# The lower part of the first hidden layer is subtracted from an f32 copy in PSUM

### What is the reference?

```python
emb = emb_tables[arange(26)[None, :], categorical_input]     # 2048 rows x 26 tables x 90
x = concatenate([emb.reshape(2048, -1), numerical_input], axis=1)          # 2048 x 2353
h = _bn(relu(x @ w1.T + b1), g1, be1)                                      # 1024 wide
h = _bn(relu(h @ w2.T + b2), g2, be2)                                      # 512 wide
h = h @ w3.T + b3                                                          # 256 wide
xc = x
for i in range(3):
    s = xc @ cross_alphas[i]
    xc = xc * s[:, None] + cross_bias[i] + xc
z = _bn(concatenate([xc, h], axis=1), bn_g, bn_b)    # _bn takes mean and variance over the rows
return sigmoid(z @ wf.T + bf)
```

### What does the change do?

The subtraction's second input lies in PSUM.

For tiles 0 to 13 ScalarE, behind `upper_h`, copies the f16 upper part as f32 into the two `tp` banks (`park_h`), and `lower_h` becomes two instructions of 128x512 that take `hf` from SBUF and the upper part from PSUM. Tiles 14 and 15 keep the single instruction. The semaphore `s_hlo` counts two for each tile, and TensorE waits for it before it writes `tp` again.

```diff
@@ -229,6 +229,7 @@
         s_dots = sem("s_dots")
         s_rownum, s_bcast, s_spread = sem("s_rownum"), sem("s_bcast"), sem("s_spread")
         s_ystep, s_yused = sem("s_ystep"), sem("s_yused")
+        s_park = sem("s_park")
         s_acc = sem("s_acc")
         s_h1 = sem("s_h1")
         s_hscale, s_hhi, s_hlo = sem("s_hscale"), sem("s_hhi"), sem("s_hlo")
@@ -313,7 +314,7 @@
                 sp.dma_start(x_spill[t * PT:(t + 1) * PT, :], nat[:, s, 0:D]).then_inc(s_spill[s], 16)
 
             def h_out(t):
-                sp.wait_ge(s_hlo, t + 1)
+                sp.wait_ge(s_hlo, 2 * (t + 1))
                 sp.dma_start(h_spill[t, :, :], hp[t % 2].rearrange("p s m r -> p (s m r)")).then_inc(s_hout[t % 2], 16)
 
             def h_in(j):
@@ -418,7 +419,7 @@
                     act.wait_ge(s_acc, M1 * t + m + 1 if t else TB * (m // TB + 1))
                     if m == 0 and t >= 2:
 
-                        act.wait_ge(s_hlo, t - 1)
+                        act.wait_ge(s_hlo, 2 * (t - 1))
                     nc.scalar.activation(hf[t % 2][:, m, :], acc_bank(t, m), ACT.Relu,
                                          bias=b1[:, m:m + 1], scale=iv_h[:, p, j:j + 1]).then_inc(s_h1, 1)
 
@@ -433,6 +434,14 @@
                     act.wait_ge(s_hout[t % 2], 16 * (t // 2))
                 nc.scalar.activation(hp[t % 2][:, 0, :, :], hf[t % 2], ACT.Copy,
                                      scale=sc_h[:, t:t + 1]).then_inc(s_hhi, 1)
+
+            def park_h(t):
+
+                act.wait_ge(s_lo, GROUPS * (t + 2))
+                act.wait_ge(s_hhi, t + 1)
+                for q in range(2):
+                    nc.scalar.copy(tp[q][:, :].rearrange("p (m r) -> p m r", m=TB),
+                                   hp[t % 2][:, 0, TB * q:TB * (q + 1), :]).then_inc(s_park, 1)
 
             def spread_rows(c):
                 act.wait_ge(s_bcast, c + 1)
@@ -471,7 +480,10 @@
                 sum_squares_h(t - 1)
                 relu_h1(t, [0])
                 upper_h(t - 1)
-                relu_h1(t, [1, 2])
+                relu_h1(t, [1])
+                if t < TILES - 1:
+                    park_h(t - 1)
+                relu_h1(t, [2])
                 if t % 2:
                     spread_rows(t // 2)
                 relu_h1(t, [3, 4])
@@ -521,7 +533,7 @@
 
             def upper_h2(j, m):
                 if m == 0 and j == 1:
-                    act.wait_ge(s_hlo, TILES)
+                    act.wait_ge(s_hlo, 2 * TILES)
                     for q in range(2):
                         act.wait_ge(s_hout[q], 16 * (TILES // 2))
                 if m == 0 and j == N2 - 1:
@@ -674,9 +686,17 @@
                 dve.sem_inc(s_hscale, 1)
 
             def lower_h(t):
-                dve.wait_ge(s_hhi, t + 1)
-                v.scalar_tensor_tensor(out=hp[t % 2][:, 1, :, :], in0=hf[t % 2], scalar=sc_h[:, t:t + 1],
-                                       in1=hp[t % 2][:, 0, :, :], op0=ALU.mult, op1=ALU.subtract).then_inc(s_hlo, 1)
+                if t < TILES - 2:
+                    for q in range(2):
+                        m = slice(TB * q, TB * (q + 1))
+                        dve.wait_ge(s_park, 2 * t + q + 1)
+                        v.scalar_tensor_tensor(out=hp[t % 2][:, 1, m, :], in0=hf[t % 2][:, m, :], scalar=sc_h[:, t:t + 1],
+                                               in1=tp[q][:, :].rearrange("p (m r) -> p m r", m=TB),
+                                               op0=ALU.mult, op1=ALU.subtract).then_inc(s_hlo, 1)
+                else:
+                    dve.wait_ge(s_hhi, t + 1)
+                    v.scalar_tensor_tensor(out=hp[t % 2][:, 1, :, :], in0=hf[t % 2], scalar=sc_h[:, t:t + 1],
+                                           in1=hp[t % 2][:, 0, :, :], op0=ALU.mult, op1=ALU.subtract).then_inc(s_hlo, 2)
 
             def h1_statistics(t, some):
                 for m in some:
@@ -1108,6 +1128,9 @@
                     pe.wait_ge(s_num[s], 16 * (t // SLOTS + 1))
                 if t:
                     pe.wait_ge(s_lo, GROUPS * t + g - 1)
+                if t >= 2 and g == 0:
+
+                    pe.wait_ge(s_hlo, 2 * (t - 1))
                 for k in range(width(g)):
                     last = nc.tensor.transpose(tp_bank(t, g)[:, k * PT:(k + 1) * PT],
                                                nat[:, s, (GK * g + k) * PT:(GK * g + k + 1) * PT], ident)
@@ -1232,6 +1255,8 @@
                     last.then_inc(s_acc2, 1)
 
             pe.wait_ge(s_h1in[0], 16)
+
+            pe.wait_ge(s_hlo, 2 * (TILES - 2))
             for k in range(EARLY):
                 pe.wait_ge(s_w2l, k + 1)
                 for m in range(M2):
```

### What did one profiled run look like?

How to read it: one execution, slowest core, us unless ns; L and a number is a source line. 1 busy time by engine, 2 the same in 40 slices (tenths; PEclk the granted TensorE clock), 3 DMA queues, 4 the chain that set the end, 5 groups by cost and what they waited for, 6 DMA issues and landing times.

```text
span 741.4 us, 20997 instructions
## 1 busy us (share of the span) xinstructions
PE 628.9 (85%) x9088; PEld 561.7 (76%) x9088; DVE 568.9 (77%) x1528; ACT 258.4 (35%) x458; POOL 437.5 (59%) x437
## 2 busy tenths in 40 slices
PE   0059699999989989897989898899969899989967
PEld 0059599999989879897989898899969854454437
DVE  5878367987888696687779785967876869997791
ACT  0085533233333414331432424143313235344320
POOL 5777777777777777777777777777730003232100
PEclk9999799999999999998999999989989999999975
DMA  8953544535354545545353533433350067125240
GB/s 311 405 116 39 103 89 82 128 42 130 40 128 66 104 66 104 117 51 128 42 130 39 130 65 38 65 38 66 40 162 2 30 261 268 66 89 237 70 192 1
DMA packets 25053, 79.33 MB, mean 107 GB/s; under 512 B 9840, under 2 KB 10240, under 8 KB 21120
## 3 DMA queue, kind: packets, MB, share of 16 engines
q0 software_dynamic: 13312, 19.20, 23.9%
q1 hardware_dynamic: 11648, 58.80, 20.4%
HBM read 55.11 MB, written 22.85 MB: 105 GB/s over the span
## 4 chain that ended last, share of the span: by engine, by line
POOL 56%; issue 18%; DVE 12%; PE 10%; ACT 2%; DMA 1%; SPq 0%; DVEq 0%; POOLq 0%; ACTq 0%
POOL nat L378 56%; DVE yb L741 2%; PE tiny L1322 2%; PE acc L1084 2%; PE acc L1085 1%; PE acc L1086 1%; DVE arena L937 1%; DMA nat<-table,index 1%; DVE yb L728 1%; DVE y_stats L747 1%; DVE yb L734 1%; PE tp L1086 1%; PE tp L1084 1%; PE tp L1085 1%; DVE w_raw L937 1%
## 5 line engine op out<-in xcount | busy, mean ns | idle before, releaser
L378 POOL DMA_INDIRECT nat<-table,index x416 | 413.4, 994 | 132.0 <-issue 126.5
L1084 PE MATMUL acc<-xT_sb,arena 128*128 128x128 f16 x2304 | 410.7, 222 | 10.0 <-ACT arena L422 6.4
L1085 PE MATMUL acc<-xT_sb,arena 128*128 128x128 f16 x2304 | 410.3, 222 | 0.0
L1086 PE MATMUL acc<-xT_sb,arena 128*128 128x128 f16 x2304 | 410.0, 222 | 0.0
L1084 PEld LDWEIGHTS acc<-xT_sb,arena 128*128 128x128 f16 x2304 | 231.4, 100 | 12.1 <-ACT arena L422 7.7
L1085 PEld LDWEIGHTS acc<-xT_sb,arena 128*128 128x128 f16 x2304 | 229.6, 100 | 1.7
L1086 PEld LDWEIGHTS acc<-xT_sb,arena 128*128 128x128 f16 x2304 | 229.5, 100 | 0.0
L741 DVE SCALAR_TENSOR_TENSOR yb<-spread,vec_sb,yb 128x256 f32<-128x256 f32 x304 | 122.7, 483 | 0.0
L422 ACT ACTIVATE arena<-acc,vec_sb,iv_h 128x128 f32<-128x128 f32 x128 | 56.5, 453 | 131.8 <-PE acc L1156 131.8
L386 POOL TENSOR_TENSOR arena<-arena 128x512 f16<-128x512 f32 x16 | 23.5, 1470 | 128.9 <-ACT arena L530 128.9
L1112 PE MATMUL tp<-const_sb,nat 128*128 128x128 f32 x293 | 54.1, 315 | 45.2 <-DMA nat<-table,index 29.1
(11 more groups left out here) (272 smaller groups left out, 849.7 us busy)
## 6 DMA issues: line engine op xcount, KB each, us to landing
x_spill<-nat SPq DMA_DIRECT2D x12, 1176.5 KB, 5.6
arena<-w1t SPq DMA_DIRECT2D x4, 2048.0 KB, 18.2
h_spill<-arena SPq DMA_DIRECT2D x16, 512.0 KB, 3.1
nat<-table,index POOLq DMA_INDIRECT x416
arena<-h_spill SPq DMA_DIRECT2D x3, 2048.0 KB, 8.0
w_raw<-x_spill SPq DMA_DIRECT2D x4, 1176.5 KB, 5.2
nat<-x_spill SPq DMA_DIRECT2D x4, 1176.5 KB, 5.3
arena<-x_spill SPq DMA_DIRECT2D x4, 1176.5 KB, 5.4
```

What stands on the lines that cost most here:

```text
L378: nc.gpsimd.indirect_dma_start(nat[:, s, f * E:(f + 1) * E], None, table_rows, bass.IndirectOffsetOnAxis(ap=index[:, t, f:f + 1], axis=0), ...
L1084: mm(out, w(0), x(0), start=first, stop=False)
L1085: mm(out, w(0), x(1), start=False, stop=False)
L1086: return mm(out, w(1), x(0), start=False, stop=last)
```

### How fast was the old version?

| | |
|---|---|
| time, median of 3 runs | 745.43 us (744.35 to 747.13) |
| the profiled execution | 743.19 us, its span 741.4 us |
| TensorE matmul, busy | 628.9 us, 85% of the span |
| VectorE, busy | 568.9 us, 77% |
| GpSimd, busy | 437.5 us, 59% |
| ScalarE, busy | 258.4 us, 35% |
| granted TensorE clock, mean | 0.947 |

### Did it help?

New time over old: 0.9829, so faster.

The changed kernel takes 731.87 us (729.6 to 732.2, four runs) against 744.89 us for the kernel before on the same chip: a ratio of 0.9829, 95% interval 0.9807 to 0.9851, so 13.0 us less. The profiled execution took 729.6 us, its span 727.8 us.

The account below looks back on a forecast made before the run. The prediction took GpSimd's gathers to bound the kernel. Fourteen subtractions at 0.85 us give 12 us, the copies and halves fitting into waits and slack: 745.4 - 12 = 733.4 us; it forecast 733.5 us, range 729 to 740.

Parts of the forecast that it names:

- The gathers bound the kernel, and a shorter gather stage shortens it one for one: GpSimd's gathers hold 56% of the chain of waits; TensorE, waiting 25.3 us for rows, and VectorE, 77% busy, can follow.
- The stretch is the price of two SBUF inputs: Gathers beside VectorE's subtraction with both inputs in SBUF take 2.00 us against 0.94; 22 us of stretch in 416 gathers.
- One subtraction is worth about 0.85 us, fourteen are worth 12: Fourteen subtractions lose their second SBUF input during the gathers: estimated 0.8 us each, summed as 14 x 0.85, 12 us.
- The two halves only cost, 2 us inside VectorE's slack: VectorE's two halves of a subtraction may take 1.4 us instead of 1.27, 2 us in all, inside its slack.
- ScalarE's copies fit into its waits: Two PSUM copies a tile on ScalarE, about 0.6 us each, 17 us in all, sit where it waits 109.0 us.
- The slower side, a stretch that stays because of the f32 read or the SBUF write: Gathers stay stretched while ScalarE's copies delay relu and TensorE by about 0.3 us a tile: 750 us; slower 0.04.

### Why was the prediction right, and which of its terms was not?

The main cause is that VectorE holds up GpSimd's gathers less, which set the time of the first 547 of 741 us. The 416 gathers take 400.0 us instead of 413.4, 13.4 us less, and the kernel takes 731.87 us instead of 744.89. The fourteen changed subtractions held gathers for 7.4 us before and for nothing after; another 6.1 us came from instructions that were not changed, the additions of the cross network, which meet the gathers at other moments after the change.

- **The gathers bound the kernel, and a shorter gather stage shortens it one for one: right.** The last gather ends 14.0 us earlier (546.6 to 532.6) and the span is 13.6 us shorter. TensorE's wait for gathered rows fell from 25.3 to 12.7 us, but its wait for VectorE's lower part of the turned tile rose from 12.2 to 17.6. Up to the end of the first layer its idle time fell by 7.8 us, and its matmuls took 5.3 us less, at a mean granted clock of 0.97 instead of 0.96. The prediction named the waits alone. With the change in the first seven tiles alone the gathers took 8.8 us less and the kernel 9.7 us less, though TensorE hardly waits for gathers so early.
- **The stretch is the price of two SBUF inputs: right.** With the copies, the waits and the halves kept and only the second input back in SBUF, the kernel took 739.6 us; with the copy in f32 but in SBUF, 738.1 us. With one long subtraction of 1.27 us that reads PSUM, no gather was held by it. The prediction had one gather of 0.94 us to go by; in the trace after, fourteen gathers start under the fourteen subtractions and none is held. The Trainium skill, page "SBUF — State Buffer", section "Who interferes with whom", says that a VectorE instruction with two SBUF inputs contends with a GpSimd instruction that reads SBUF. By that rule, the traces agree: 2.00 against 0.94 us over a subtraction with both inputs in SBUF, 0.95 over one with an input in PSUM.
- **One subtraction is worth about 0.85 us, fourteen are worth 12: the total came out near, the term was mis-sized.** The prediction took the stretch to grow with the overlap; its working gives 0.80 us for one subtraction, and the sum took 0.85 (with 0.80 it is 11.2 us). In the traces a gather is held only if the instruction has begun by about the gather's start and still runs 0.13 us after it, and then to that instruction's end. Ten of the fourteen subtractions held one, for 7.4 us in all, 0.53 us for each of the fourteen; the other four started 0.06 to 0.07 us behind a gather and let it pass. With the additions replaced in both kernels by instructions with one SBUF input (which makes the results wrong), the change was worth 8.1 us (731.93 to 723.83). That the time came out at 731.87 us where 733.5 was forecast is luck in part. The other 5 to 6 us came from code that the change leaves alone and that the prediction did not name: the additions of the cross network held gathers for 11.7 us before and 5.6 us after, because they start at another moment against the gathers. With one subtraction from both banks, 0.13 us shorter, they held them for 9.8 us and the kernel took 734.35 us; with two tiny instructions put in behind every second subtraction, to shift them back, 5.5 us and 731.6 us.
- **The two halves only cost, 2 us inside VectorE's slack: half right.** The pair takes 1.40 us instead of 1.27 and VectorE has room for it. But with both inputs in SBUF the halves alone, and nothing else of the change, brought the kernel to 737.75 us from 744.59: a gather can get in between two instructions. That gain is not added to the one of PSUM: an instruction that holds nothing need not be cut.
- **ScalarE's copies fit into its waits: right.** The 28 copies take 0.583 us each, 15.4 us in all, and TensorE's wait for relus is 3.2 us before and after.
- **The slower side, a stretch that stays because of the f32 read or the SBUF write: did not happen.** The subtraction still reads f32 from SBUF and writes f16 to SBUF, and no gather is stretched over it.

### What carries over to other kernels?

Where GpSimd's indirect gathers set the time, look at what VectorE runs beside the long ones: every long instruction with two SBUF inputs can hold one, and one input in PSUM, or several short instructions in place of a long one, ends or shortens the hold. Count the holds by which of the two starts first, and by whether the instruction still runs 0.13 us after the gather's start, not by overlap, and expect the holds of other instructions to shift with any small change on VectorE: a part of a measured gain can be such a shift, and a gain in two places need not be the sum of its parts.

### What was not expected of the hardware?

- A gather that is held by an instruction with two SBUF inputs ends 0.80 to 0.82 us after the end of that instruction, for the additions of 0.7 us and for the subtractions of 1.27. An instruction that starts 0.06 us behind the gather does not hold it, though it runs beside it for the rest of its time. With starts from 0.07 us ahead of the gather to 0.02 us behind it, both outcomes were seen. Several in a row sometimes hold it through all of them (2.75 us before, over a subtraction and two additions, the gather from 338.38 to 341.13) and sometimes let it in between (1.18 us with the halves). What decides between the two was not found.
- A shift of about 0.12 us on VectorE went with 3.9 us in the gathers' sum (403.9 against 400.0, one traced run each): where the additions start 0.01 us behind a gather they hold it for 1.17 us, and where they start 0.12 us behind it they let it pass. In four blocks of the cross network's work the additions stood the first way in the one kernel, and in three of them the second way in the other.
- On one chip three of twelve runs of the kernel before took 736.5 to 738.9 us, the others 742.8 to 745.5. That is as much as the halves alone gained, with no edit at all. That gathers and VectorE fell into another alignment there is a guess; no trace of such a run was taken.
